# Experts: down projection four slots behind the up projection, one gate bank, one more products bank

## The edit

The down projection of a chunk comes four slots behind its up projection instead of three, with four pairs of hidden tiles instead of three (in e3 the fourth is the first of the idle k tiles of attention). There is one gate bank instead of two; the bank so freed is one more for products, five in e1 and four in e3. The last chunk of a block puts its gate and up rows into a products bank. In e3 the routing of the second batch begins one slot later and is cut into smaller stages by name, with the same operations in a slot as before; the transposes of its weights move from slots 45 to 48 to slots 46 to 49.

```diff
-                         q_head, out_dram=out_dram, beside=late, sums_stored=sums_stored)
+                         q_head + k_head[:1], out_dram=out_dram, beside=late, sums_stored=sums_stored)
...
-    CW, HIDDENS, DOWN_AFTER = 8, BUFS, 3
+    CW, HIDDENS, DOWN_AFTER = 8, 4, 4
...
-        GATE, UP, Y, YT = 0, 2, 6, 7
-        UPS = 4 if beside is None else 3
-        SIDE = (UP + 3, YT)
+        GATE, UP, Y, YT = 0, 1, 6, 7
+        UPS = 5 if beside is None else 4
+        SIDE = (UP + 4, YT)
...
+        def gate_bank(n):
+            return UP + n % UPS if n % CH == CH - 1 else GATE
...
-                if n >= 2:
-                    pe.wait_ge(product if (n - 2) % CH == CH - 1 else silued, n - 1)
+                if c == CH - 1:
+                    pe.wait_ge(hidden_ready, n - UPS + 1)
+                elif n >= 2:
+                    pe.wait_ge(silued, n - 1 if c == 0 else n)
+                elif n:
+                    pe.wait_ge(silued, n)
...
-                    last = pe.matmul(ps[:, GATE + n % 2, :], wgate[wp][:, cols], xnT[xp][:, tokens],
+                    last = pe.matmul(ps[:, gate_bank(n), :], wgate[wp][:, cols], xnT[xp][:, tokens],
...
-                act.activation(silu[0:r, n % 2, :], ps[0:r, GATE + n % 2, :], ACT.Silu).then_inc(silued, 1)
+                act.activation(silu[0:r, n % 2, :], ps[0:r, gate_bank(n), :], ACT.Silu).then_inc(silued, 1)
...
-                up = ps[TAIL_UP:TAIL_UP + TAIL, GATE + n % 2, :]
+                up = ps[TAIL_UP:TAIL_UP + TAIL, UP + n % UPS, :]
...
-                else:
-                    dve.wait_ge(hidden_ready, n - UPS + 1)
...
-    TURNS = (19, 21, 26, 31)
+    TURNS = (19, 21, 26, 32)
...
-            if n == 45 + i:
+            if n == 46 + i:
...
-        if n == 39:
+        if n == 40:
             self.exps_shared(act, 1)
             self.exps(act, 1)
...
-        if n == 37:
+        if n == 38:
             self.route(dve, 1, 0)
-        if 39 <= n < 44:
-            self.route(dve, 1, n - 38)
+        if 40 <= n < 45:
+            self.route(dve, 1, 2 * (n - 40) + 1)
+            if n < 44:
+                self.route(dve, 1, 2 * (n - 40) + 2)
```

More of the change, by code:

```diff
@@ L581, in expert_phase @@
         part = tb("part", [P, 2, BLK])
-        hidden = [[room[i][:, m * SEQ // 2:(m + 1) * SEQ // 2].bitcast(F32R) for i in range(HIDDENS)] for m in (HI, LO)]
+        if len(room) > BUFS:
+            more = [room[BUFS][:, m * SEQ // 2:(m + 1) * SEQ // 2].bitcast(F32R) for m in (HI, LO)]
+        else:
+            more = [tb("hidden" + name, [P, BLK], F32R)[:] for name in ("_hi", "_lo")]
+        hidden = [[room[i][:, m * SEQ // 2:(m + 1) * SEQ // 2].bitcast(F32R) for i in range(BUFS)] + [more[m]] for m in (HI, LO)]
         yT = tb("yT", [P, BLK])
         block = tmp.enter_context(nc.Block())
-        GATE, UP, Y, YT = 0, 2, 6, 7
-        UPS = 4 if beside is None else 3
-        SIDE = (UP + 3, YT)
+        GATE, UP, Y, YT = 0, 1, 6, 7
+        UPS = 5 if beside is None else 4
+        SIDE = (UP + 4, YT)
         N = NB * CH
+        def gate_bank(n):
+            return UP + n % UPS if n % CH == CH - 1 else GATE
         @block.tensor
@@ L1525, in route @@
             self.then(dve, dve.reciprocal(top[:, 2, :], top[:, 1, :]))
+        elif stage == 2:
             self.then(dve, dve.tensor_tensor(prob, ex, wide(top[:, 2, :]), ALU.mult))
             self.then(dve, dve.tensor_reduce(top[:, 0, :], prob, AX.X, ALU.max))
-        elif stage == 2:
+        elif stage == 3:
             self.then(dve, dve.tensor_tensor(key, prob, wide(top[:, 0, :]), ALU.is_equal))
             self.then(dve, dve.tensor_tensor(key, key, rank, ALU.mult))
+        elif stage == 4:
             self.then(dve, dve.tensor_reduce(top[:, 3, :], key, AX.X, ALU.max))
@@ L1533, in route @@
             self.then(dve, dve.scalar_tensor_tensor(rest, first, -2.0, prob, ALU.mult, ALU.add))
-        elif stage == 3:
+        elif stage == 5:
             self.then(dve, dve.tensor_reduce(top[:, 1, :], rest, AX.X, ALU.max))
@@ L1537, in route @@
             self.then(dve, dve.tensor_tensor(key, key, rank, ALU.mult))
+        elif stage == 6:
             self.then(dve, dve.tensor_reduce(top[:, 3, :], key, AX.X, ALU.max))
             self.then(dve, dve.tensor_tensor(both, key, wide(top[:, 3, :]), ALU.is_equal))
-        elif stage == 4:
+        elif stage == 7:
             self.then(dve, dve.tensor_tensor(both, both, first, ALU.add))
             self.then(dve, dve.tensor_tensor(top[:, 4, :], top[:, 0, :], top[:, 1, :], ALU.add))
+        elif stage == 8:
             self.then(dve, dve.reciprocal(top[:, 5, :], top[:, 4, :]))
@@ L1613, in tail_dve @@
         self.keep_low(dve, BPS - 1, M + BPS - 1)
-        for stage in range(6):
+        for stage in range(10):
             self.route(dve, 0, stage)
```

## The program it belongs to

```python
probs = softmax(x @ gate_w.T)
topk_w, topk_i = top_k(probs, 2)
combine = sum(one_hot(topk_i, 8) * (topk_w / sum(topk_w))[..., None], axis=1)
g = einsum('th,ehi->eti', x, w_gate)          # 8 experts, 128 -> 176
u = einsum('th,ehi->eti', x, w_up)
eo = einsum('eti,eih->eth', silu(g) * u, w_down)
out = einsum('te,eth->th', combine, eo)
out = out + sigmoid(x @ shared_gate_w.T) * ((silu(x @ sw_gate) * (x @ sw_up)) @ sw_down)
```

## The kernel as it stood

| | |
|---|---|
| median of three runs | 1901.61 us |
| the profiled execution's own time | 1906.93 us |
| its span | 1905.1 us |
| TensorE matmul busy | 1791.9 us (94%) |
| VectorE busy | 1615.3 us (85%) |
| ScalarE busy | 1454.3 us (76%) |
| GpSimd busy | 344.2 us (18%) |

### Profiler output for the unedited kernel

How to read it: one execution, slowest core, us unless ns; L and a number is a source line. 1 busy time by engine, 2 the same in 40 slices (tenths; PEclk the granted TensorE clock), 3 DMA queues, 4 the chain that set the end, 5 groups by cost and what they waited for, 6 DMA issues and landing times. The chain is left out here.

```text
span 1905.1 us, 37687 instructions
## 1 busy us (share of the span) xinstructions
PE 1791.9 (94%) x14923; PEld 754.7 (40%) x14923; DVE 1615.3 (85%) x1934; ACT 1454.3 (76%) x2709; POOL 344.2 (18%) x416
## 2 busy tenths in 40 slices
PE   5699997869999999999999999999999999899998
PEld 3477875711222222222222222222222223377776
DVE  6466665689999999999999999999999993377765
ACT  2355553615999999999999999999999996556554
POOL 4266660210000000000000000000000000145565
PEclk9799996857999999999999999999999998899999
DMA  4444330220010010001001001000000100433452
GB/s 116 89 121 126 118 99 1 85 98 1 20 36 22 20 31 27 20 26 33 20 21 37 20 20 35 23 20 30 28 20 26 33 28 3 87 108 113 107 138 72
DMA packets 66309, 98.81 MB, mean 52 GB/s; under 512 B 11995, under 2 KB 33312, under 8 KB 66116
## 3 DMA queue, kind: packets, MB, share of 16 engines
q1 hardware_dynamic: 61974, 94.32, 17.4%
q10 hardware_dynamic: 4160, 2.10, 0.4%
HBM read 84.94 MB, written 11.04 MB: 50 GB/s over the span
## 5 line engine op out<-in xcount | busy, mean ns | idle before, releaser
L1290 DVE TENSOR_REDUCE at_mx<-ps 128x1 f32<-128x1024 f32 x1024 | 1165.7, 1211 | 10.3 <-PE ps L1202 8.2
L1157 ACT ACTIVATE at_prob<-ps 128x512 f32<-128x512 f32 x2048 | 1097.9, 596 | 77.6 <-PE ps L1220 32.1
L1230 PE MATMUL ps<-at_prob,vals 128*32 128x256 f32 x8192 | 657.0, 392 | 13.3 <-ACT at_sums L1164 13.3
L1202 PE MATMUL ps<-k_head,q_head 48*128 48x512 bf16 x2048 | 638.9, 392 | 14.7 <-PEq L789 7.8
L1220 PE MATMUL ps<-q_head,k_head 51*128 51x512 bf16 x1924 | 584.6, 383 | 2.8 <-ACT at_prob L1157 2.8
L1230 PEld LDWEIGHTS ps<-at_prob,vals 128*32 128x32 f32 x8192 | 162.4, 108 | 429.0 <-ACT at_prob L1157 408.0
L674 POOL TENSOR_TENSOR e_part<-e_silu,e_cw 128x512 f32<-128x512 f32 (+1 forms) x208 | 268.0, 1289 | 304.8 <-DMA e_cw<-comb_rows 120.8
L688 DVE TENSOR_TENSOR ps<-e_part,ps 128x512 f32<-128x512 f32 (+1 forms) x208 | 144.7, 696 | 166.5 <-POOL e_part L674 166.2
L1220 PEld LDWEIGHTS ps<-q_head,k_head 51*128 51x128 bf16 x1924 | 117.9, 93 | 404.3 <-ACT at_prob L1157 385.1
L644 ACT ACTIVATE e_silu<-ps 128x512 f32<-128x512 f32 (+1 forms) x208 | 124.2, 597 | 158.7 <-PE ps L598 157.8
L651 ACT ACTIVATE q_head<-ps 128x512 fp32r<-128x512 f32 (+1 forms) x208 | 124.2, 597 | 49.3 <-DVE ps L688 38.2
(11 more groups left out here) (229 smaller groups left out, 1112.0 us busy)
## 6 DMA issues: line engine op xcount, KB each, us to landing
e_cw<-comb_rows SPq DMA_DIRECT2D x80, 256.0 KB, 3.3
e_cw<-comb_rows SPq DMA_DIRECT2D x32, 224.0 KB, 3.1
e_cw<-comb_rows SPq DMA_DIRECT2D x32, 192.0 KB, 3.1
q_head<-q_rows SPq DMA_DIRECT2D x64, 96.0 KB
k_head<-k_rows SPq DMA_DIRECT2D x64, 96.0 KB
e_cw<-comb_rows SPq DMA_DIRECT2D x32, 160.0 KB, 2.8
e_cw<-comb_rows SPq DMA_DIRECT2D x48, 96.0 KB, 2.6
e_cw<-comb_rows SPq DMA_DIRECT2D x32, 128.0 KB, 3.0
```

Of the source, the lines that this page charges most:

```text
L1157: act.activation(prob[:, g % PROBS, c, :], ps[:, S + bank(i, g, c, last), :], ACT.Exp).then_inc(exped, 1)
L1202: one = pe.matmul(ps[:, at, :], q[i][HALF:HALF + KR, (j // CHUNKS) * P:(j // CHUNKS + 1) * P], k[i][HALF:HALF + KR, c * BLK:(c + 1) * BLK] ...
L1230: done_one = pe.matmul(ps[32 * j:32 * j + 32, O, half * HALF_BLK:(half + 1) * HALF_BLK], vals[i][:, g, :], prob[:, g % PROBS, 2 * half + j ...
L1290: dve.tensor_reduce(mx[i][:, j // 2, j % 2:j % 2 + 1], ps[:, at:at + 2, :].rearrange("p a t -> p (a t)"), AX.X, ALU.max).then_inc(max_redu ...
```

## Timing with the edit

The kernel needs nearly the same time, 0.3% less.

The changed kernel takes 1896.06 us (median of 15 runs) against 1901.53 us of the kernel before, timed beside it: ratio 0.997, 95% interval 0.9959 to 0.9981, a gain of 5.7 us (3.6 to 7.8). The forecast was 1901.2 us, no change that matters.

The account below looks back on a forecast made before the run. TensorE was taken to bound both expert phases. The terms, -0.8 + 0.2 - 1.4 + 0.6 + 1.0 = -0.4 us, gave 1901.2 us, no change that matters; range 1897.5 to 1903.5 us.

Parts of the forecast that it names:

- the first one: Steady part of the expert phases: TensorE, busy 49.87 of 50 us, leaves a deeper pipeline almost nothing to take.
- The routing stretch: Last expert phase, where VectorE routes between its products: 0.8 us won, 0.2 and 1.0 us lost.
- the fourth products bank: Routing stretch: an up matmul can start about one slot, 2 us, earlier; 0.8 us won of the wait.
- the square root: Routing stretch: 0.2 us lost around ScalarE's square root, where its table changes.
- the later weights of chunk 52: Last phase: second batch's routing weights stored a slot (2 us) later, chunk 52's need unchanged; 1.0 us new TensorE wait.
- The strongest way to the faster side: Fourth bank removes nearly all routing-stretch waits, later weights stay hidden: 1896.5 us; faster by over 0.2% given 0.11.
- lost at the start by one gate bank: Start of the first phase: one gate bank less costs about 0.6 us.
- won in each drain: Both phase ends: one more down stands behind the last gate, shortening each drain by 0.7 us, 1.4 in all.
- most of the 8.4 us of waiting: Last phase: up matmuls wait 8.4 us for a products bank, mostly where VectorE does the routing between its products.

## Afterwards

### Why the prediction was wrong

The forecast was 1901.2 us, no change, within 1897.5 to 1903.5; the kernel takes 1896.06 us against 1901.53, a ratio of 0.997 (0.9959 to 0.9981), 5.7 us (3.6 to 7.8). A second measurement, with four runs of twelve some 20 us longer, gave 0.9985 (0.9955 to 1.0015) and does not narrow this.

**Main cause: a wait at every block boundary that the sum had no term for.** The kernel before kept the last chunk of a block, gate and up rows together, in a gate bank until its product had been made. The gate of the chunk two further on needs that bank: it started 0.22 us late, and the slot behind it lost 0.13 us more. The block period of the first phase was 27.12 us, and with the last chunk in a products bank it is 26.76 us. From the gate of the eighth chunk to that of the last that is 200.03 and 200.22 us in the two traces of the kernel before and 197.5 in both of the changed one: 2.5 to 2.7 us. The kernel before with this part alone had all of that in the first phase and a ratio of 0.9983 (0.9972 to 0.9995), some 3.2 us; with the four slots alone the period stayed at 27.1 us and the ratio was 1.0007 (0.9982 to 1.0033). The last three blocks of the last phase, where no late work stands beside the slots, went from 80.04 and 80.07 to 78.86 us: 1.2 us more, and together 3.7 to 3.9 us of the 5.7. These 1.2 us need a second part: with the last chunk moved alone the three blocks took 80.79 us, since up matmuls and gates then waited for the three products banks, and only with the fourth are both waits gone. What the fourth bank gives without the move was not run.

**The step that failed** is the first one: that TensorE, busy 49.87 of 50 us in the steady part, left a deeper pipeline "almost nothing to take there". The busy share is not the pace. A matmul is recorded as 0.39 us long while the next starts 0.23 us after it, so a pause of 0.22 us hides almost wholly under the record before it; in the 189 us from the second block to the last gate the view of waits lists not one wait of a matmul. The same view for the weight loads lists seven waits for VectorE's product there, 3.4 us, in both traces of the kernel before, and none after the change. The Trainium skill, "Perfetto Trace Analysis", section "Identifying the Most-Contended Engine", says that matmul busy time is no good measure of how near TensorE is to its best, because pipelined matmuls look smaller in the trace. The trace agrees that busy time is no measure: it rose from 49.87 to 50.00 us of 50, the matmuls from 219 to 222. But the records here look larger than the pace, 0.39 us against 0.23, not smaller. The wait stood in the diff as well, as the condition on the product of the chunk two back that the change takes out, and the sum put it at nothing without a reason.

**The routing stretch: net right, its parts too small.** Forecast were 0.8 us won by the fourth products bank, 0.2 lost round the square root and 1.0 lost to the later weights of chunk 52: 0.4 lost. Blocks 2 to 5 of the last phase went from 124.42 and 124.43 to 124.88 and 125.15 us: 0.5 to 0.7 us lost. Inside, the two blocks ahead of the routing lost 0.2 us in sum, the block with the routing won 1.3 us (34.56 to 33.20, 34.57 to 33.26), and the block after it lost 1.6 to 1.8 (27.47 to 29.11, 27.48 to 29.32), as GpSimd waited 3.66 us for weights instead of 1.24. With the routing put back a slot that wait vanished, and the routing block lost 3.8 us (33.20 to 37.03); some 2 us of these are longer waits, and some 1.6 us, by estimate, a stretch of half clock that the changed kernel doesn't have there. The strongest way to the faster side, 1896.5 us, named nearly the measured time, but by the routing stretch, which gained nothing: its number was luck.

**Start and drains: unlike the forecast, and mixed with the clock.** Forecast were 0.6 us lost at the start by one gate bank and 0.7 us won in each drain (from the last gate to the end of the last down). At full clock a drain takes 6.2 us with three slots and with four. The fourth slot puts one more down, 0.68 us, behind the last gate, so that one down fewer stands at the start, and what is won shows there. From the first gate to the eighth the kernel before took 17.70 and 18.78 us; the three traces of the changed banks with four slots took 15.96 to 16.01. Two pairs of traces with as much half clock, 3.4 us each, though up to 3 us apart in place, part the two changes. With three slots the changed banks took 17.83 us and the old banks with the last chunk moved 17.76: one gate bank less cost 0.1 us there, not 0.6. With the old banks, four slots took 15.80 us and three 17.70: 1.9 us won, of which 0.68 is the down that moved.

In the changed kernel the same gain is mixed with the clock: the three traces of the changed banks with four slots show no half clock there, and the five others 3.4 or 6.8 us of it. The changed banks with three slots make the same matmuls up to the fourth up, wait as long (2.62 against 2.56 us), and fall to half clock as the wait ends; the next slot then takes 3.75 us instead of 1.88, although it holds only one down, 0.68 us, more. So over 1 us of the 1.8 between these two is clock. Whether the change keeps the clock up, or three out of three is chance, stays open.

**Block 1 of the last phase: no term in the sum.** It goes the other way, from 41.33 and 42.23 to 42.42 and 42.93 us. The forecast placed most of the 8.4 us of waiting in the routing stretch. By the trace 4.3 us lie there, and the longest single wait, 3.1 us (4.2 in the second trace), lies 17 us into block 1; after the change a gate waits 3.1 and 3.7 us for a silu at the same place. The changed banks with three slots took only 39.31 us for this block, with as much half clock as the 42.42. So the fourth slot seems to cost some 3 us there, by one pair of traces; how, no run shows.

Counted against the second trace of the kernel before, both phases with their drains fell from 476.13 us to 472.07 and 472.82: 3.3 to 4.1 us, of which the block boundaries are 3.9. The gain at the start and the losses in block 1 and the routing stretch nearly cancel. The 3.3 to 4.1 us lie at the low end of the measured interval. What stands between them and its middle, 5.7 us, is not shown; the clock is a candidate, which fell in the drains of the kernel before in one of its two traces and in none of the changed one's.

### What to carry to other kernels

Judge an engine that looks full by its pace: count the matmuls in equal stretches, or take the distance from start to start through one whole period and compare the slots in it. A bank (or tile) that is held longer for one item of a period than for the others stalls whoever takes it next, once per period; look for that item among the waits of the code, and ask the profile for the waits of the weight loads too: they named this one where the matmuls showed none. A part of a change that pays in one place may need another part elsewhere: here the last chunk's bank pays in the last phase only with the fourth products bank.

### What the runs showed of the hardware

The pause of TensorE cost more than itself here: the matmul behind the late gate followed after 0.34 us instead of 0.23 (102.53 to 102.87), about a third of the 0.36 us per boundary. The Trainium skill, "Perfetto Trace Analysis", section "Optimization Strategy", says that the same gap coming back on the engine that should be full can mean that there isn't PSUM or SBUF enough for the next tile. The trace agrees, with a gap of 0.22 us that came back at each block of the first phase and went when the tile got another bank.

TensorE's granted clock differs between executions of one kernel at the same place. The first drain of the kernel before fell to 1.2 GHz (granted clock 0.5) for its last 3 us in one trace and took 7.55 us; in the other it ran at 2.4 GHz (granted clock 1.0) until 0.7 us after its last down and took 6.19 us. In three of the experiments' traces 3.4 us of half clock stood in the middle of the last phase too, within 2.1 us of the end of a wait of TensorE of 2.5 to 2.7 us; the two traces of the changed kernel had none there. At half clock matmuls followed each other every 0.43 us, at full clock every 0.23. Differences of 1 to 2 us between two single traces at starts and drains are therefore no evidence of a change; the stretches between them repeated within 0.3 us where the clock stayed full.
